# Cell sweeps: three of 25 target one-hot tiles per half superblock on ScalarE, the others on VectorE

### What does this kernel compute?

```python
def gcn_conv(x, W, b, row, col, n_nodes):
    xw = x @ W
    ones = jnp.ones(row.shape[0], dtype=x.dtype)
    deg = jax.ops.segment_sum(ones, col, num_segments=n_nodes)
    dinv = jnp.where(deg > 0, jax.lax.rsqrt(deg), 0.0)
    norm = dinv[row] * dinv[col]
    msgs = norm[:, None] * xw[row]
    out = jax.ops.segment_sum(msgs, col, num_segments=n_nodes)
    return out + b
h = jax.nn.relu(gcn_conv(x, W1, b1, row, col, n))
h = jax.nn.relu(gcn_conv(h, W2, b2, row, col, n))
```

### What was edited?

ScalarE makes the last three target one-hot tiles of each half: it negates the three columns of target numbers, takes |target column − number| for each tile, and turns the three into one-hots with relu(1 − distance). VectorE makes the other 22. ScalarE's loop is rewritten so that the distances stand between its copies of the packs, and the relu behind the fifth copy; TensorE waits for it ahead of the 23rd tile.

```diff
+ACT_TILES = 3
...
+        BY_DVE = HALF_TILES - ACT_TILES
+        minus = pair(sb, "minus", [P, ACT_TILES])
+        apart = pair(lambda n, shape: sb(n, shape, BF16), "apart", [P, ACT_TILES, DSTS])
...
                         t = g * PACK + c - h * HALF_TILES
+                        if t == BY_DVE:
+                            pe.wait_ge(act_dst, n * 2 + h + 1)
                         mm = pe.matmul(sum_ps[h][0:wide, 0:DSTS], rows[b][:, c, :], to_dst[h][:, t, :],
...
+                def negate(n, h):
+                    dst = k["cell_dst"][:, bass.ds(n, 1), h * HALF_TILES + BY_DVE:(h + 1) * HALF_TILES]
+                    nc.scalar.activation(minus[h][:, :], dst.rearrange("p o t -> p (o t)"), ACT.Copy, scale=-1.0)\
+                      .then_inc(measured, 1)
+                def distance(n, h, t):
+                    if t == 0:
+                        act.wait_ge(measured, (n * 2 + h) * (1 + ACT_TILES) + 1)
+                    nc.scalar.activation(apart[h][:, t, :], k["from1"][:, 0:DSTS], ACT.Abs, bias=minus[h][:, t:t + 1])\
+                      .then_inc(measured, 1)
+                def to_one_hot(n, h):
+                    act.wait_ge(measured, (n * 2 + h + 1) * (1 + ACT_TILES))
+                    act.wait_ge(spread, n * PACKS + (h + 1) * HALF_PACKS)
+                    nc.scalar.activation(to_dst[h][:, BY_DVE:, :], apart[h][:, :, :], ACT.Relu, scale=-1.0,
+                                         bias=one_col[:, 0:1]).then_inc(act_dst, 1)
+                def half(n, h, copies):
+                    negate(n, h)
+                    for c in range(HALF_PACKS):
+                        if copies is not None:
+                            copy(copies, (1 - h) * HALF_PACKS + c)
+                        if c < ACT_TILES:
+                            distance(n, h, c)
+                    to_one_hot(n, h)
...
+                half(0, 0, None)
+                with act.Fori(0, SUPERS - 1, 1) as n:
+                    half(n, 1, n)
+                    half(n + 1, 0, n)
+                half(SUPERS - 1, 1, SUPERS - 1)
+                for c in range(HALF_PACKS):
+                    copy(SUPERS - 1, HALF_PACKS + c)
...
-                    for t in range(HALF_TILES):
+                    for t in range(BY_DVE):
                         made = dve.tensor_scalar(to_dst[h][:, t, :], k["from1"][:, 0:DSTS], current[h][:, t:t + 1], None,
                                                  ALU.is_equal)
```

More of the change, by code:

```diff
@@ L1133, in cell_sweep @@
         HALF_PACKS = PACKS // 2
+        BY_DVE = HALF_TILES - ACT_TILES
+        minus = pair(sb, "minus", [P, ACT_TILES])
+        apart = pair(lambda n, shape: sb(n, shape, BF16), "apart", [P, ACT_TILES, DSTS])
+        act_dst, measured, ones_made, one_col = sem("act_dst"), sem("measured"), sem("ones_made"), sb("one_col", [P, 1])
         with nc.Block() as block:
@@ L1194, in _, with copy @@
             def _(act):
-                act.sem_inc(copied, HALF_PACKS)
[L1196 to L1202, removed]
+                def copy(n, g):
+                    b = g % HALF_PACKS
+                    act.wait_ge(gathered, n * PACKS + g + 1 + PACKS)
+                    act.wait_ge(spread, n * PACKS + g + 1 + HALF_PACKS)
+                    nc.scalar.activation(rows[b][:, :, :].rearrange("p c f -> p (c f)"), rows_ps[b][:, 0:PACK * wide],
+                                         ACT.Copy).then_inc(copied, 1)
@@ L1204, in _ @@
+                act.sem_inc(copied, HALF_PACKS)
+                act.wait_ge(ones_made, 1)
+                half(0, 0, None)
[5 more added lines that the diff above has]
+                    copy(SUPERS - 1, HALF_PACKS + c)
             @block.vector
             def _(dve):
+                dve.memset(one_col[:, :], 1.0).then_inc(ones_made, 1)
```

### What did one profiled run look like?

One profiled execution on the slowest core, in us unless ns is written; L12 is line 12 of the kernel. 1 busy time (PEld: TensorE's weight loads), 2 busy tenths in 40 slices (PEclk: granted clock), 3 DMA queues, 4 the chain that ended last, 5 costly groups with the idle time before them and its releaser, 6 DMA issues. The chain is left out here.

```text
span 18069.8 us, 315870 instructions
## 1 busy us (share of the span) xinstructions
PE 13832.7 (77%) x90210; PEld 10270.1 (57%) x90210; DVE 14107.8 (78%) x36234; ACT 3512.3 (19%) x6730; POOL 9545.5 (53%) x9706
## 2 busy tenths in 40 slices
PE   7999999997777777774333377777777999999998
PEld 5666666666666666664222255555555555555555
DVE  8999999983333333338999999959998999989996
ACT  1111111111000000001000044434443222222222
POOL 6777777774777777771222200000002777777774
PEclk9888888885555555555555599979998999999998
DMA  1111111110111111110000033313332111111111
GB/s 37 28 28 28 28 28 28 28 27 15 17 17 17 17 17 17 17 17 9 1 1 1 1 129 134 133 62 129 133 133 68 18 18 18 18 18 18 18 18 15
DMA packets 996527, 680.08 MB, mean 38 GB/s; under 512 B 743750, under 2 KB 911411, under 8 KB 995988
## 3 DMA queue, kind: packets, MB, share of 16 engines
q1 hardware_dynamic: 694254, 524.34, 9.9%
q0 software_dynamic: 302240, 155.35, 6.0%
HBM read 669.12 MB, written 9.60 MB: 38 GB/s over the span
## 5 line engine op out<-in xcount | busy, mean ns | idle before, releaser
L529 PE MATMUL weighted_weights_ps<-weighted_w_out,weighted_hidden 128*128 128x256 f32 x12600 | 3891.1, 436 | 591.0 <-DVE weighted_to_s L654 515.0
L529 PEld LDWEIGHTS weighted_weights_ps<-weighted_w_out,weighted_hidden 128*128 128x128 f32 x12600 | 2328.3, 205 | 2444.8 <-issue 1634.8
L740 PE MATMUL coupled_win<-coupled_onehot,coupled_prod 128*125 128x64 f32 x12500 | 2785.3, 419 | 1142.7 <-DVE coupled_prod L788 1142.7
L359 POOL DMA_INDIRECT weighted_rows<-x_after_convolved,weighted_idx x3140 | 3039.3, 968 | 1045.6 <-issue 942.9
L359 POOL DMA_INDIRECT weighted_rows<-in_x,weighted_idx x3140 | 3028.3, 964 | 1013.6 <-issue 935.5
L725 POOL DMA_INDIRECT coupled_rows<-x_after_weighted,coupled_idx x3125 | 2955.5, 946 | 1146.0 <-issue 952.3
L740 PEld LDWEIGHTS coupled_win<-coupled_onehot,coupled_prod 128*125 128x125 f32 x12500 | 2670.8, 329 | 1257.2 <-DVE coupled_prod L788 1257.2
L1220 DVE TENSOR_SCALAR cells_to_dst<-from,cells_current 128x224 bf16<-128x224 bf16 x12500 | 2389.9, 273 | 18.1
L784 DVE TENSOR_TENSOR coupled_prod<-coupled_harm,coupled_rows 128x640 f32<-128x640 f32 x625 | 515.4, 825 | 2381.1 <-DMA coupled_rows<-x_after_weighted,coupled_idx 2381.1
L1176 PE MATMUL cells_sum_ps<-cells_to_dst,cells_rows 128*96 128x224 bf16 x12500 | 1703.6, 267 | 687.6 <-DVE cells_to_dst L1220 687.6
L649 DVE TENSOR_TENSOR weighted_v_v<-weighted_weights_ps,weighted_scaled 128x320 f32<-128x320 f32 x3768 | 1956.2, 573 | 0.0
(11 more groups left out here) (204 smaller groups left out, 14514.0 us busy)
## 6 DMA issues: line engine op xcount, KB each, us to landing
cells_src<-cell_sources SPq DMA_DIRECT2D x500, 800.0 KB, 4.1
weighted_feat<-in_ef SPq DMA_DIRECT2D x635, 80.0 KB
weighted_rows<-in_x,weighted_idx POOLq DMA_INDIRECT x3140
weighted_rows<-x_after_convolved,weighted_idx POOLq DMA_INDIRECT x3140
coupled_rows<-x_after_weighted,coupled_idx POOLq DMA_INDIRECT x3125, 2.4
weighted_idx<-in_src_blocks SPq DMA_DIRECT2D x1264, 2.5 KB
weighted_sh<-in_sh SPq DMA_DIRECT2D x1264, 10.0 KB
coupled_sh<-in_sh SPq DMA_DIRECT2D x630, 22.5 KB
```

What stands on the lines that cost most here:

```text
L359: pool.indirect_dma_start(rows[s][:, t, :], None, table, bass.IndirectOffsetOnAxis(ap=idx[s][:, t:t + 1].bitcast(U32), axis=0))\
L529: mm = pe.matmul(banks[bank][:, t * WPATHS:(t + 1) * WPATHS], hidden[slot][:, t * P:(t + 1) * P], w_out[:, :], start=True, stop=True)
L740: mm = pe.matmul(win_ps[s][0:OCH, c * WINDOW:(c + 1) * WINDOW], prod[s][:, t, c * OCH:(c + 1) * OCH], onehot[s][:, t, :], start=(t == 0), ...
```

### What were the times without the change?

| | before |
|---|---|
| time, median of 3 | 18041.62 us (18037.58 to 18050.91) |
| the profiled execution: its time, its span | 18071.57 us, 18069.8 us |
| granted TensorE clock, mean | 0.781 |
| VectorE busy | 14107.8 us, 78% |
| TensorE busy | 13832.7 us, 77% |
| ScalarE busy | 3512.3 us, 19% |

### Did it help?

Change in run time: -1.6%.

| | before | after |
|---|---|---|
| time, median of 4 | 18044.54 us (18037.58 to 18050.91) | 17764.28 us (17746.92 to 17771.78) |
| the profiled execution: its time, its span | 18071.57 us, 18069.8 us | 17768.01 us, 17766.2 us |
| mean granted clock | 0.781 | 0.777 |
| busy VectorE / TensorE / ScalarE | 14107.8 / 13832.7 / 3512.3 us | 13817.6 / 13857.5 / 4319.8 us |

The ratio is 0.9843, with a 95% interval of 0.9826 to 0.9860: 280 us less by the medians; the forecast was 17,760 us.

The account below looks back on a forecast made before the run. VectorE was taken to set the pace of the sweeps' halves: 287 us off it, less a few for late copies, would bring 18044.54 us to 17,760 us, with a range of 17,735 to 17,860.

Parts of the forecast that it names:

- What bounds a half: In the sweeps, VectorE's instructions set a half's 6.17 us, of which the 25 target one-hots fill 4.78.
- The size: Three one-hots off VectorE at 0.191 us each: 0.574 us a half, 287 us over 500 halves of both sweeps.
- TensorE stays behind: At the half's turn, 0.574 us comes off TensorE's idle 1.38 us, so it does not become the limit.
- ScalarE's load: Added instructions take 2.1 to 2.4 us a half beside copies of 2.86: 5.0 to 5.3 of 5.59 us.
- Late copies: Copies behind a distance or the relu come late at the half's turn, costing a few us of the 287.
- The other side: ScalarE as new limit of a half: about 6.65 us, 0.48 more, kernel 18,280 us; chance of slower 0.08.

Follow-up runs that it names:

- run 500: Not a label of a run: the words say that the two cell sweeps run 500 halves of 25 tiles.

### Why was the prediction right?

**What bounds a half.** The two cell sweeps run 500 halves of 25 tiles, or five packs of five; in each, ScalarE copies the packs that TensorE has gathered, and TensorE multiplies them by the target one-hots (the scatter). The prediction said that VectorE's instructions set the length of a half (6.17 us), and that what comes off VectorE comes off the kernel. That is the main cause of the 280 us. With only the three tiles taken off VectorE and none of ScalarE's work (the three tiles held zeros), the kernel took 17767.61 us, as long as the 17764.28 us of the whole change. With ScalarE's work alone and VectorE making all 25, it took 18040.76 us against 18049.04 before. VectorE is busy 497 of 500 us of the second sweep before and after.

**The size.** The prediction priced a target one-hot tile at 0.191 us, the group's busy time over its count, and got 287 us for 3 × 500 tiles. The sweeps gave 282.3 us by the trace (first addition to last: 3340.0 us before, 3057.7 after), or 0.188 a tile. The small difference is the last instruction of each run: consecutive one-hots overlap, and the last of a run, which nothing overlaps, counts with its full 0.27 us in the mean, but stays. A run of 25 takes 4.78 us, which is (4.78 − 0.27) / 24 = 0.188 from start to start; one of 22 takes 4.21 to 4.22. The kernel's medians fell by 280 us.

**TensorE stays behind.** It was to keep about 0.8 us of its 1.38 us of idle time at the half's turn, where it goes over from one half's scatter to the next; it kept 0.81 at one turn of the trace and 0.74 at the next. After the change the trace puts most of that idle time down to ScalarE's copies (66 of 89 waits from 12,500 to 13,000 us). This is a tie and not a cause: the scatter needs the copy of the half's first pack, which at one such turn ended at 13101.57 us of the trace, and the one-hots, which ended at 13103.17; it started at 13103.30, just after the copy of the third pack (13103.23), which it does not need. Whichever engine is named, the scatter starts 0.12 to 0.14 us after the last one-hot, at all 74 turns read, as it did before the change. With ScalarE doing nothing but copies, and VectorE 22 tiles, the trace names the copies just the same (63 of 90 waits).

**ScalarE's load.** This step was mis-sized, without harm. The prediction took 2.1 to 2.4 us more in a half, 5.0 to 5.3 in all, and feared little room under 5.59. Measured were 399.04 us busy in 500, with 447 copies, or 89.4 halves: 4.46 us a half, 1.6 more than the 231.79 / 81.2 = 2.85 before. The single instructions were not cheaper than taken. ScalarE's groups over both sweeps, with busy us, mean ns of one and idle time before:

```profile
L1218 ACT ACTIVATE cells_apart<-from,cells_minus 128x224 bf16<-128x224 bf16 x1500 | 724.6, 483 | 0.1
L1224 ACT ACTIVATE cells_to_dst<-cells_apart,cells_one_col 128x672 bf16<-128x672 bf16 x500 | 422.9, 846 | 0.1
L1212 ACT ACTIVATE cells_minus<-cell_dst 128x3 f32 x496 | 95.6, 193 | 0.0
...
L576 ACT ACT_TABLE_LOAD x1 | 1.3, 1283 | 17.7 <-PE weighted_hid_ps L520 17.7
```

A distance took 0.48 us against 0.37 taken, the relu 0.85 against 0.8 to 1.1, the negation 0.19 against 0.2. By these durations the addition would be 3 × 0.483 + 0.846 + 0.193 = 2.49 us, more than the prediction's. What the sum lacked is that an instruction starts before the one ahead of it has ended. The sequence of copies and distances after the change:

```profile
13101.01 0.56 ACT L1206 ACTIVATE cells_rows<-cells_rows_ps 128x480 bf16<-128x480 f32 x1
13101.46 0.48 ACT L1218 ACTIVATE cells_apart<-from,cells_minus 128x224 bf16<-128x224 bf16 x1
13101.83 0.57 ACT L1206 ACTIVATE cells_rows<-cells_rows_ps 128x480 bf16<-128x480 f32 x1
13102.28 0.48 ACT L1218 ACTIVATE cells_apart<-from,cells_minus 128x224 bf16<-128x224 bf16 x1
```

Copy and distance together last 1.04 us by their durations and take 13101.83 − 13101.01 = 0.82 us of ScalarE's time; each hides about 0.1 us behind its neighbour. So two errors partly cancelled: the distances were priced too low, and the overlap was left out. The Trainium skill, "ScalarE: Activation LUTs", section "What ACT_TABLE_LOAD costs", states 280 ns + 0.833 ns a column for an instruction with a bias from memory and an overlap of about 93 ns between neighbours. By that a distance of 224 columns would be 467 ns and the relu of 672 would be 840, both estimates from the page's figures; the trace, with 483 and 846 and about 0.1 us of overlap, agrees.

**Late copies.** The prediction allowed a few us for copies that come late at the half's turn. The copies did come later: at the turn of 13,108.89 us that of the half's first pack began 0.49 us after its gather ended, where with ScalarE doing nothing but copies it was 0.12 us. But it ended at 13107.31, 1.6 us before the scatter that needed it began, and no cost of it shows: with ScalarE doing nothing but copies the two sweeps took 3057.4 us instead of 3057.7, while two kernels with the same work on VectorE differ by 3.7 us. That the forecast of 17,760 us came within 5 us is in part luck: this allowance, about 5 us, made up for the tile that was priced 0.003 us too high, and the runs after the change spread over 25 us.

**The other side.** It was ScalarE as the new limit with three tiles, at 6.65 us a half, which took each added instruction at 0.52 us, the relu at 1.5 and 0.1 lost at each of two waits. The distances took 0.48 and the relu 0.85, and ScalarE was busy 4.46 us of each half, so this did not come about. The mechanism is real but begins later: with four tiles on ScalarE VectorE was still the limit (17657.63 us). With five, ScalarE was busy 493 of 500 us, a half took 5.54 us, TensorE's scatter started about 1 us after VectorE's last one-hot and 0.04 to 0.06 us after ScalarE's copy of the pack that it needed, and the kernel took 17735.53 us, slower than with four.

### What carries over to other kernels?

Where one engine is busy all the time in a stage and sets its pace, as VectorE here with 497 of 500 us, each instruction moved off it is worth its share of that engine's run (start to start, not its full duration), until the engine that takes it over is full. Here a target one-hot freed 0.188 us of VectorE and cost about 0.55 us of ScalarE (4.46 us a half with three tiles, 464.28 / 92.6 = 5.01 with four), and it still paid up to four tiles, because ScalarE had been idle for more than half of the time (busy 231.79 of 500 us). Up to four tiles the copies that came later by it cost nothing, as TensorE gathers two packs ahead; what less lead would cost, no run shows. The Trainium skill, "Perfetto Trace Analysis", section "Optimizing Scalar/DVE Operations", says that moving work to ScalarE may make sense where VectorE is saturated, although VectorE is faster where one of its 2x or 4x performance modes is available; the runs agree (17657.63 us with four tiles moved), and they put the end of it between four and five tiles.

When the engine that a wait is put down to changes, look at which semaphore counts the wait really needs and when those were reached, before calling that engine the new limit. With three tiles on ScalarE the copy named was not needed; with five it was. Two events 0.01 to 0.06 us apart can exchange names without anything else having changed.

### What did the runs show of the hardware?

ScalarE went from copies to absolute values to relus without a table load in the sweeps: idle before the 1500 distances and the 500 relus was 0.1 us each in total, and the one load between 10,350 and 13,600 us (1283 ns, the row above) belongs to the next stage. The Trainium skill, "ScalarE: Activation LUTs", section "Table sets: the hidden batching unit", says that relu, copy and abs are part of every table set; the trace agrees.

A ScalarE instruction's cost beside its columns is paid once, so width helps: with three, four and five tiles the relu took 846 ns for 672 columns, 1032 for 896 and 1229 for 1120, or 0.83 to 0.88 ns for each further column, where a distance of 224 alone took 483 ns. VectorE's one-hots took 272 to 274 ns each whether ScalarE was busy 232, 399 or 493 of 500 us, so ScalarE's work beside them, on the same one-hot buffers, did not slow them.
